# Moving normalisations, scaling and the degree sum between engines, with a new order of work, in a stack of four graph layers

**Profile.** How to read it: one execution, slowest core, us unless ns; L and a number is a source line. 1 busy time by engine, 2 the same in 40 slices (tenths; PEclk the granted TensorE clock), 3 DMA queues, 4 the chain that set the end, 5 groups by cost and what they waited for, 6 DMA issues and landing times.

```text
span 1393.0 us, 32474 instructions
## 1 busy us (share of the span) xinstructions
PE 1319.9 (95%) x9705; PEld 1132.3 (81%) x9705; DVE 1162.7 (83%) x3449; ACT 899.1 (65%) x2677; POOL 623.1 (45%) x1094
## 2 busy tenths in 40 slices
PE   4799999999999999999999999999999999999975
PEld 4688888888888888888888888888888888888863
DVE  2588888888888889888888888888988888888873
ACT  3466666667666666766666766666676666676641
POOL 3135444345554345545434454443554543445442
PEclk8899999999999999999999999999999999999996
DMA  5000000000000000000000000000000000000000
GB/s 186 14 14 21 20 11 16 12 20 20 20 11 16 12 20 20 20 20 11 16 12 20 20 20 19 12 13 15 20 20 20 11 16 12 20 20 20 9 8 8
DMA packets 35588, 28.32 MB, mean 20 GB/s; under 512 B 7664, under 2 KB 34416, under 8 KB 35568
## 3 DMA queue, kind: packets, MB, share of 16 engines
q1 hardware_dynamic: 33984, 27.27, 6.2%
q0 software_dynamic: 176, 0.52, 0.2%
q10 hardware_dynamic: 1408, 0.27, 0.1%
HBM read 19.67 MB, written 8.39 MB: 20 GB/s over the span
## 4 chain that ended last, share of the span: by engine, by line
issue 35%; POOL 24%; DVE 20%; PE 13%; ACT 2%; POOLq 1%; DVEq 1%; ACTq 0%
POOL rs L1441 9%; DVE prob L1124 7%; POOL rs L1439 4%; POOL resid L1478 3%; POOL resid L1480 3%; PE PS L405 3%; DVE neg_max L1115 3%; PE PS L401 2%; PE PS L402 2%; POOL xout L1496 2%; PE PS L526 2%; ACT yT_hi L914 2%; POOL gate L1464 2%; POOL yT_lo L1509 1%; DVE xT_lo L1057 1%
## 5 line engine op out<-in xcount | busy, mean ns | idle before, releaser
L1439 POOL TENSOR_TENSOR rs<-mv,eps_c 128x1 f32<-128x1 f32 (+1 forms) x288 | 60.2, 209 | 343.8 <-DVE mv L1065 343.7
L1124 DVE SCALAR_TENSOR_TENSOR prob<-prob,rl,gate 128x128 f32<-128x128 f32 x512 | 199.7, 450 | 6.6 <-DVE rl L1121 0.4
L833 ACT ACTIVATE prob<-PS,neg_max 128x128 f32<-128x128 f32 x512 | 180.1, 381 | 3.0 <-DVE neg_max L1115 1.8
L1441 POOL TENSOR_TENSOR rs<-rs,mhalf 128x1 f32<-128x1 f32 (+1 forms) x288 | 165.5, 575 | 22.6
L816 ACT ACTIVATE qk<-PS 128x512 f32<-128x512 f32 x128 | 76.5, 599 | 120.5 <-PE PS L479 120.4
L475 PE MATMUL PS<-xT_hi,wqk_hi 128*128 128x256 f32 x512 | 137.9, 290 | 6.4 <-DVE wk_lo L1050 4.3
L476 PE MATMUL PS<-xT_hi,wqk_lo 128*128 128x256 f32 x512 | 134.2, 284 | 0.0
L1505 POOL TENSOR_TENSOR z<-z,bk_bc 128x256 f32<-128x256 f32 x64 | 48.7, 780 | 188.5 <-ACT z L892 188.5
L833 ACT ACTIVATION_READ_ACCUMULATOR prob<-PS,neg_max 128x1 f32 x512 | 113.0, 221 | 0.0
L475 PEld LDWEIGHTS PS<-xT_hi,wqk_hi 128*128 128x128 f32 x512 | 98.4, 192 | 13.9 <-issue 11.5
L479 PE MATMUL PS<-xT_lo,wqk_hi 128*128 128x256 f32 x512 | 103.1, 283 | 0.0
(11 more groups left out here) (215 smaller groups left out, 4383.7 us busy)
## 6 DMA issues: line engine op xcount, KB each, us to landing
xin<-in_x_dram SPq DMA_DIRECT2D x32, 256.0 KB, 2.7
out_dram<-xout SPq DMA_DIRECT2D x32, 256.0 KB, 2.2
adj_in<-in_adj_dram SPq DMA_DIRECT2D x32, 128.0 KB, 2.1
wqkv_raw<-in_L_gnn_W_qkv_dram SPq DMA_DIRECT2D x1, 1536.0 KB, 7.7
w_raw<-in_L_gnn_W_dram SPq DMA_DIRECT2D x3, 512.0 KB, 11.8
mask_bc<-in_nodemask_dram SPq DMA_DIRECT2D x32, 32.0 KB, 2.9
wk_raw<-in_L_gnn_Wk_dram SPq DMA_DIRECT2D x3, 256.0 KB, 10.7
wout_raw<-in_L_gnn_W_out_dram SPq DMA_DIRECT2D x1, 512.0 KB, 12.3
```

The lines of the kernel that those rows point to most:

```text
L833: last = act.activation(prob[:, t, h, :], PS[:, bank, k * P:(k + 1) * P], ACT.Exp, bias=neg_max[:, t, h:h + 1], accum_out=row_sum[:, t, h: ...
L1124: last = dve.scalar_tensor_tensor(prob[:, t, h, :], prob[:, t, h, :], rl[:, t, h:h + 1], gate[:, t], ALU.mult, ALU.add)
L1439: step.done(pool.tensor_tensor(rs[:, n, gs, 0], mv[:, n, gs, 1], eps_c[:].to_broadcast([P, graphs]), ALU.add))
L1441: return pool.tensor_tensor(rs[:, n, gs, 1], rs[:, n, gs, 0], mhalf[:].to_broadcast([P, graphs]), ALU.pow)
```

**Old kernel.**

| what | value |
|---|---|
| median of 3 runs | 1391.9 us |
| the profiled execution | 1394.77 us, span 1393.0 us |
| granted TensorE clock, mean | 0.982 |
| TensorE matmul (PE) busy | 1319.9 us, 95% of the span |
| TensorE weight load (PEld) busy | 1132.3 us, 81% |
| VectorE (DVE) busy | 1162.7 us, 83% |
| ScalarE (ACT) busy | 899.1 us, 65% |
| GpSimd (POOL) busy | 623.1 us, 45% |
| PE, DVE, ACT, POOL busy from 300 to 700 us | 393.00, 349.65, 268.48, 187.39 of 400 us |

**Computes.**

```python
x = LN(x + attention(x, mask, adj))           # 8 heads; softmax/3 + adj/3 + exp(-adj)/3, then W_out
x = LN(x + hypergraph(x, adj))                # below
x = LN(x + diffusion(x, adj))                 # relu(x Wk0 + T x Wk1 + T T x Wk2 + bk), T from adj*exp(e)
x = LN(x + relu([x, adj x / deg] @ W3^T))     # deg = row sums of adj

def conv(x, W, b):                            # twice, relu and a layer norm between; y + x at the end
    H  = (adj != 0);  w = adj[0]              # w: first row of adj
    Dn = 1 / (H @ w)  where H @ w > 0         # degree sum, one value a node
    Be = 1 / H.sum(axis=0)
    return Dn * (H @ (Be * (H.T @ (x @ W)))) + b
```

**Modification.**

- The results of all four normalisations are written by ScalarE as `Identity(scale*x + bias)`; GpSimd forms the bias in a third small operation (`scale_shift`).
- The scaling of the incidence matrix (`BHT`) moves from GpSimd to ScalarE, and the scaling of the second product of the hypergraph layer (`hw`) from ScalarE to VectorE, with the bias row added there. ScalarE's `u_` (bias row times degree) and doubled copy go away: the first normalisation is written twice as large, with `w1t` halved.
- The degree sum: TensorE's `D_` goes away; the first row of adj is brought to all partitions (`wrow`), and VectorE sums with an accumulating operation (`Dsum_`).
- One more pair of columns in `wk2` holds the gate values times SLOPE, instead of a VectorE operation.
- For the next pair x is requested ahead of adj.
- The lists of TensorE, ScalarE, VectorE and GpSimd have new orders; the PSUM banks are dealt anew.

```diff
-        bank_S = (0, 3)
+        bank_S = (1, 5)
...
-            def D_(i):
-                pe.wait_ge(dve_HT, i + 1)
-                pe.wait_ge(dve_wone, i + 1)
-                for g in range(G):
-                    last = pe.matmul(PS[:, bank_D, 2 * g:2 * g + 2], HT[:, g, :], wone[:, g, :], start=True, stop=True)
-                last.then_inc(pe_D, 1)
...
+            def normalise(dst, src, n, g, scale_ready, value, done):
+                act.wait_ge(scale_ready, value)
+                act.activation(dst, src, ACT.Identity, scale=rs[:, n, g, 1:2], bias=rs[:, n, g, 0:1]).then_inc(done, 1)
+
+            def BHT_(i):
+                act.wait_ge(dve_Be, i + 1)
+                for g in range(G):
+                    act.activation(BHT[:, g], HT[:, g], copy, scale=Be[:, g:g + 1]).then_inc(act_BHT, 1)
...
+                def Dsum_(g):
+                    dve.wait_ge(a_in, i * 16 + 16)
+                    dve.wait_ge(w_in, i * 16 + 16)
+                    dve.wait_ge(dve_Dn, i)
+                    dve.scalar_tensor_tensor(dprod[:, g], adj_in[:, g], 0.0, wrow[:, g], ALU.not_equal, ALU.mult,
+                                             accum_out=dcol[:, g:g + 1]).then_inc(dve_Dsum, 1)
...
+                def hw_(g):
+                    dve.wait_ge(pe_hw, j * G + g + 1)
+                    dve.wait_ge(pool_rsh, j * G + g + 1)
+                    dve.scalar_tensor_tensor(hw[:, g], PS[:, bank_hw[g], 0:D], rs[:, NORMH, g, 1:2], bw_bc[:], ALU.mult, ALU.add)\
+                        .then_inc(dve_hw, 1)
...
+            def scale_shift(step, n, g, ready, value, factor=1.0):
+                step.done(scale(step, n, g, ready, value, factor))
+                settle(pool)
+                return pool.tensor_scalar(rs[:, n, g, 0:1], mv[:, n, g, 0:1], rs[:, n, g, 1:2], -1.0, ALU.mult, ALU.mult)
```

More of the change, by code:

```diff
@@ L73, in gnn_stack_kernel @@
         wk01 = pair("wk01", [P, DC, 2, D])
-        wk2 = pair("wk2", [P, DC, D + 2])
+        wk2 = pair("wk2", [P, DC, D + 4])
         w3t = pair("w3t", [P, DC, 2, D])
@@ L185, in gnn_stack_kernel @@
         bA, bB, bD, bC, bE, bP, bQ, bR = range(8)
[L186 to L191, removed]
-        bank_S = (0, 3)
-        bank_PT = (1, 4)
[L194 to L209, removed]
+        bank_adjT = 7
+        bank_xT0 = 7
+        bank_qk = (0, 3, 1, 7)
+        bank_v = (3, 0)
+        bank_AT = 5
+        bank_S = (1, 5)
+        bank_PT = (1, 4)
+        bank_PV = (1, 0)
+        bank_y0 = (7, 4)
+        bank_ax = (2, 5)
+        bank_h = (6, 4)
+        bank_hT = (0, 4)
+        bank_y1 = (4, 0)
+        bank_xT2 = 5
+        bank_Z01 = (6, 5)
+        bank_Z2 = (4, 2)
+        bank_si = (3, 0)
+        bank_T1 = (6, 7)
+        bank_T2 = (0, 6)
+        bank_xT3 = (6, 1)
+        bank_Z3 = (6, 3)
+        bank_T3 = (4, 6)
+        bank_hw = (7, 0)
         def sem(name):
@@ L243, in gnn_stack_kernel @@
-        (pool_resid0, pool_BHT, pool_gate, pool_rs0) = (
-            sem("pool_" + n) for n in ("resid0", "BHT", "gate", "rs0"))
+                                        "adjTb", "mrow", "mbc", "BHT", "x1"))
+        (dve_xT0, dve_HT, dve_mcol, dve_Be, dve_Dsum, dve_Dn, dve_max, dve_attn, dve_OT, dve_y0, dve_mv0, dve_deg) = (
+            sem("dve_" + n) for n in ("xT0", "HT", "mcol", "Be", "Dsum", "Dn", "max", "attn", "OT", "y0", "mv0", "deg"))
+        (pool_resid0, pool_gate, pool_rs0) = (sem("pool_" + n) for n in ("resid0", "gate", "rs0"))
@@ L252, in gnn_stack_kernel @@
[L252 to L259, removed]
+        (act_ax, act_relu, act_hT, act_x2, act_xT2, act_Z01, act_Z2, act_E, act_Y, act_x3, act_xT3, act_za, act_zb,
+         act_aT, act_al, act_out) = (
+            sem("act_" + n) for n in ("ax", "relu", "hT", "x2", "xT2", "Z01", "Z2", "E", "Y", "x3", "xT3", "za", "zb",
+                                        "aT", "al", "out"))
@@ new lines, in gnn_stack_kernel @@
+        (dve_ax, dve_hb, dve_mvh, dve_hT, dve_hw, dve_y1, dve_mv1, dve_xT2, dve_Z2, dve_sj, dve_al, dve_Y, dve_Yl, dve_o2,
+         dve_mv2, dve_xT3, dve_zb, dve_o3, dve_mv3, dve_alw, dve_degm) = (
+            sem("dve_" + n) for n in ("ax", "hb", "mvh", "hT", "hw", "y1", "mv1", "xT2", "Z2", "sj", "al", "Y", "Yl", "o2",
+                                      "mv2", "xT3", "zb", "o3", "mv3", "alw", "degm"))
+        (pool_resid1, pool_rsh, pool_rs1, pool_rs2, pool_rs3, pool_aT, pool_z0, pool_Yl) = (
+            sem("pool_" + n) for n in ("resid1", "rsh", "rs1", "rs2", "rs3", "aT", "z0", "Yl"))
@@ L436, in set_up @@
                 pe.wait_ge(set_lo, FIRST_FROM_SBUF)
-                group(None, None, 0)
+                xT0_(0)
+                pe.wait_ge(act_xT0, 1)
+                pe.wait_ge(dve_xT0, 1)
+                adjT_(0)
                 pe.wait_ge(act_adjT, 1)
+                qk_(0, 0)
+                pe.wait_ge(act_qk, 1)
+                qk_(0, 1)
                 pe.wait_ge(act_qk, 2)
-                pe.wait_ge(dve_xT0, 1)
                 pe.wait_ge(set_beta, 2)
@@ L604, in Z_ @@
                 for c in range(DC):
-                    high(PS[:, bank_Z2[g], 0:D + 2], both(xT2, A, c, g), both(wk2, A, c), c == 0)
+                    high(PS[:, bank_Z2[g], 0:D + 4], both(xT2, A, c, g), both(wk2, A, c), c == 0)
                 for c in range(DC):
@@ L609, in Z_ @@
                 for c in range(DC):
-                    last = low(PS[:, bank_Z2[g], 0:D + 2], both(xT2, A, c, g), both(wk2, A, c), c == DC - 1)
+                    last = low(PS[:, bank_Z2[g], 0:D + 4], both(xT2, A, c, g), both(wk2, A, c), c == DC - 1)
                 last.then_inc(pe_Z2, 1)
@@ L665, in group @@
                 if B:
-                    hT_(j, 0)
-                    hT_(j, 1)
+                    h_(j, 1)
                 if F:
+                    after(pe, act_qk, 4, s, 3)
                     S_(i, 0)
                 if B:
+                    hT_(j, 0)
+                if F:
+                    S_(i, 1)
+                if B:
+                    hT_(j, 1)
                     hw_(j, 0)
@@ L676, in group @@
                     v_(i, 0)
[L677 to L679 removed]
+                    after(pe, dve_y1, 2, s - 1, 2)
+                    v_(i, 1)
+                if L:
+                    xT0_(n)
                 if B:
@@ L702, in group @@
                     PV_(i, 0)
+                if B:
+                    T1_(j, 0)
                 if L:
-                    xT0_(n)
+                    after(pe, act_E, 4, s - 1, 4)
+                    after(pe, act_v, 2, s, 2)
+                    qk_(n, 0)
+                if B:
+                    T1_(j, 1)
                 if F:
-                    after(pe, act_E, 4, s - 1, 4)
                     PT_(i, 1)
                 if B:
-                    T1_(j, 0)
-                    T1_(j, 1)
+                    after(pe, act_qk, 4, s + 1, 1)
+                    T2_(j, 0)
+                if L:
+                    qk_(n, 1)
+                if B:
+                    T2_(j, 1)
                 if F:
+                    after(pe, dve_o2, 2, s - 1, 1)
+                    PV_(i, 1)
                     W_(i, 0)
-                    PV_(i, 1)
                 if B:
[L715 to L719, removed]
+                    after(pe, dve_o2, 2, s - 1, 2)
+                    xT3_(j, 0)
                 if F:
@@ L722, in group @@
                 if B:
-                    xT3_(j, 0)
+                    xT3_(j, 1)
+                    after(pe, dve_xT3, 2, s - 1, 1)
+                    Z3_(j, 0)
+                    Z3_(j, 1)
+                    after(pe, dve_y0, 2, s, 2)
+                    T3_(j, 0)
+                if F:
+                    AT_(i)
                 if L:
@@ L960, in group @@
                     Z01_(j, 0)
-                    Z01_(j, 1)
-                    E_(j, 1)
-                    Z2_(j, 1)
-                if F:
-                    AT_(i)
-                if B:
-                    al_(j, 0)
-                    al_(j, 1)
+                    E_(j, 0)
+                    Z2_(j, 0)
+                if F:
+                    v_(i, 1)
+                if B:
+                    Z2_(j, 1)
+                    al_(j, 0)
+                    E_(j, 1)
+                    Z01_(j, 1)
                 if F:
                     OT_(i, 0)
-                    carry(i)
+                if B:
+                    al_(j, 1)
+                    Y_(j, 0)
+                if L:
+                    qk_(n, 0)
+                if B:
+                    Y_(j, 1)
+                if F:
                     PT_(i, 1)
-                if L:
-                    xT0_(n)
                 if B:
-                    Y_(j, 0)
-                    Y_(j, 1)
+                    x3_(j, 0)
                 if F:
@@ L984, in group @@
                     xT3_(j, 0)
+                    x3_(j, 1)
                     xT3_(j, 1)
+                if F:
+                    BHT_(i)
+                if B:
+                    Z3_(j, 0)
+                if F:
```

(176 more changed lines are left out.)

325 lines of the change are left out of this document (130 added, 195 removed).

**After the run.** Faster: a run takes 1.2% less time than it did.

The changed kernel took 1376.85 us (median of four runs, 1375.92 to 1378.53) against 1392.18 us before: a ratio of 0.9881, 95% interval 0.9865 to 0.9896, or some 15 us less (forecast: 40 us less).

What follows compares the result with a forecast made beforehand. TensorE was taken to bound the middle of the run, busy 393 of 400 us. From 1392 us, 15 for the degree product and 25 for small stalls were subtracted, giving 1352 us, range 1322 to 1392.

Steps and rivals of the forecast that it cites:

- The degree product's 15 us: TensorE's four two-column matmuls in each pair: dropping them saves 0.47 us a pair for certain, about 15 us in all.
- A third of the small stalls, 25 us: TensorE's new order, around second hop and last layer's transposes: recovers a third of 2.4 us stalls, 0.8 a pair.
- The x2 chain "should just fit": Second normalisation on ScalarE behind both softmax passes: some 9.3 us on ScalarE and TensorE until the transposes, so in time.
- VectorE "loses four of its normalisations; it is not the limit": VectorE gets the degree sum but loses four normalisations, so it does not limit the kernel; no size in us given.
- The route to slower: ScalarE's chain to x2 arrives 1.5 us late in every pair, giving about 1424 us; chance of slower 0.15.
- The tail: The end of the run after the loop: gains and losses there about equal.

**Why the prediction was right in its direction and wrong in its size.**

The gain of 15 us is what is left of two larger sums. In a step of the loop (one pair of graphs) four places on TensorE became 1.6 us shorter, other places about 1.2 us longer, and the degree product, whose time went to a longer wait for x2, is no part of the gain. The main cause that the runs show is the order of TensorE's list at the first transition products (0.58 us of the 1.6), where a query product now stands between the two. With the second graph's product put back directly behind the first's, the changed kernel took 1412.26 us, 1.3% slower than before instead of 1.2% faster, so this place alone decides whether the change pays. That run keeps VectorE's new list, so it doesn't show what the old order cost in the old kernel. For the attention transposes (0.54 us) and the layer-3 and value products (0.46 us together) no run separates TensorE's order from the work taken off VectorE. By the traces either would have been enough at the second graph's attention transposes: counted from the pair's first score product, TensorE comes to them 2.5 us later than before (21.05 against 18.53 us), and VectorE has their operands 2.1 us earlier (17.12 against 19.23 us). What kept the gain small is the place of the outputs in ScalarE's list; moved, they gave another 17 us.

*The degree product's 15 us.* This step failed. The prediction took the 0.47 us that the product held TensorE as time that goes "for certain". But the transposes behind it needed x2, which VectorE finished only after TensorE had begun them. With the product alone left out, the kernel before took 1393.29 us against 1393.02; with the product put back into the changed kernel, directly ahead of the same transposes, it took 1374.69 us against 1376.85. The product had filled a wait. The row needed was in the trace before. VectorE writes x2's second half from 701.51 to 701.97, and the transposes behind the product began at 701.83:

```profile
701.51 0.46 DVE L1070 TENSOR_SCALAR x<-ysb,mv,rs 128x256 f32<-128x256 f32 x1 [0.71 <-POOL rs L1441]
```

*A third of the small stalls, 25 us.* The forecast was that other products put between a result and its use recover 0.8 us a pair, around the second hop and around the last layer's transposes. Such gains came, but hardly there: the second hop's products became 0.01 us shorter, the transposes of x3 0.11 and the last layer's weight products 0.05, and the last adjacency product 0.16 us longer. The 1.6 us a pair, some 50 us over 32 pairs, were won elsewhere, twice as much as forecast, and with the degree product worth nothing only this surplus covers the longer steps: that the direction came out right is partly luck. The x2 transposes took up all that the degree product freed, and steps at other places became about 1.2 us longer, which the sum left out. With smaller differences, 0.53 us a pair, between 15 and 16 us in the loop, are left.

*What was missed.* The largest new wait is the first score product's. The outputs stand on ScalarE ahead of the mask and the query copies, and they wait for GpSimd's three small operations; ScalarE's list is served in order, so the copy that the score product needs stood behind them for about 4 us after TensorE had finished its operand. With only the two outputs moved behind the copies, the changed kernel took 1359.54 us, 17 us less. The prediction checked ScalarE's chain ahead of x2 alone, not that ahead of the queries.

*The x2 chain "should just fit".* It didn't, by 0.48 us of idle time in each pair. Yet that isn't what kept the gain small: with x2 written by VectorE again, the gap was gone and the kernel took 1378.16 us, since the attention transposes then waited for VectorE.

*VectorE "loses four of its normalisations; it is not the limit".* It loses six a pair, three for each of the two graphs. It was busy 327.59 of 400 us after the change, so on average it isn't the limit; yet at the attention transposes its list decided what moving x2 was worth.

*The route to slower* (x2 1.5 us late in every pair) didn't come to pass. *The tail*, held to be even, became 3.9 us shorter, and the setup 2.3 us longer, which nearly cancels.

**What to carry to other kernels.**

Before counting an operation's time as gained, look at what the next operation on that engine waits for: if its operand lands later than the removed operation ended, nothing is gained. When work moves to another engine, read that engine's list in order and ask what stands behind the moved operation; one that waits for a slow producer holds up everything after it, and a later place in the list can be worth more than the move. In a tightly balanced loop a wait removed at one place often comes back at the next, so test the place, not the idle time.

**What the runs showed of the hardware.**

Matmul busy time misled here. From 300 to 700 us TensorE was busy 393.00 us before, 389.45 after the change, 393.04 in the fastest kernel (outputs moved) and 383.42 in the slowest (transition products back to back). The Trainium skill, page "Perfetto Trace Analysis", section "Identifying the Most-Contended Engine", says that matmul busy time is a poor measure of the distance to the roofline, and that the busy share of the weight loads and the arithmetic done are better ones. The runs agree: the five kernels with the same weight loads rank by it (341.84 us at 1359.54 us, 336.67 at 1376.85 and 336.70 at 1378.16, which took the same time, 334.79 at 1393.29, 329.43 at 1412.26), and not by matmul busy time, which is higher in the kernel that took 1393.29 us (390.86) than after the change. The two kernels with the degree product have four more loads a pair and don't compare with these. With the same loads a pair this figure mostly counts the pairs in the stretch; it doesn't say where time is lost.

VectorE's operations with two SBUF operands vary with what GpSimd does. Two residual additions of the changed kernel, with GpSimd's operations beside them (VectorE and GpSimd timelines):

```profile
711.07 0.79 DVE L1287 SCALAR_TENSOR_TENSOR ysb<-ysb,x 128x256 f32<-128x256 f32 x1
713.14 0.43 DVE L1287 SCALAR_TENSOR_TENSOR ysb<-ysb,x 128x256 f32<-128x256 f32 x1
710.84 0.74 POOL L1578 TENSOR_TENSOR yT_lo<-yv,yT_hi 128x256 fp32r<-128x256 f32 x1 [2.88 <-ACT yT_hi L924]
713.01 0.55 POOL L1520 TENSOR_TENSOR rs<-rs,mhalf 128x1 f32<-128x1 f32 x1
```

The addition beside a GpSimd operation of 256 columns took 0.79 us, the one beside a power of one column 0.43. The Trainium skill, page "SBUF — State Buffer", section "SBUF: two separate sides", describes a port pair that one of the two holds for a whole instruction while the other is blocked. The first addition fits it roughly; the second doesn't, since it ran inside the power's 0.55 us without being held up, so here the width of GpSimd's operation counts. The attention weighting of one head shows the same. Between 100 and 1300 us of the kernel before, 115 of 464 heads ran beside a GpSimd operation of 128 or more columns and took 781 ns on average, the other 349 took 345 ns. In the changed kernel these were 58 heads (589 ns); 152 beside one-column operations took 351 ns and 254 beside none 338. The mean over the whole run fell from 450 to 372 ns, some 1.2 us a pair on VectorE, as fewer heads met wide work of GpSimd.

A step of 256 columns takes TensorE 117 to 118 ns in the kernel before, also without the degree product, and 119 to 120 ns in the changed kernel and its variants, while the steps of 512 columns became slightly shorter in some products (233 to 230 ns for those of the low part of the values' weights). The granted clock is 1.00 in both. The cause was not tested; it adds under 0.1 us a pair in the query products.
